# The second weight chunk of each slot is multiplied on GpSimd instead of VectorE

### What does this kernel compute?

```python
def fp4_quant_dequant(x):                       # blocks of 16 along the last axis
    scale = max(max|xb| / 6.0, 1e-12)
    q = _GRID[searchsorted(_MID, |xb / scale|)] * sign(xb / scale) * scale
gate, y = fp4_linear(xn, w_gate), fp4_linear(xn, w_up)
x = x + attention(xn) + fp4_linear(silu(gate) * y, w_down)
```

### What was edited?

GpSimd gets its own `w_divide`, which it runs for each slot's second chunk behind the layer norm's scales. Chunk by chunk, `quant` waits for the engine that multiplied. `wrc` becomes two buffers. On VectorE, the rounding and rescaling of the last slot's chunk move from before the attention output (`attend_out`) to behind it.

```diff
+BY_POOL = [c for j in range(NTT) for c in slot_chunks(j)[1:]]
...
+def nth(c):
...
+    if c in BY_POOL:
+        return BY_POOL.index(c)
+    return c - sum(1 for b in BY_POOL if b < c)
...
-    wrc = rr.place("wrc", [128, 64], F32)
-    xam, xrc = wam, wrc
+    wrc = [rr.place(f"wrc{i}", [128, 64], F32) for i in range(2)]
+    xam, xrc = wam, wrc[0]
...
                 # GpSimd
+                def w_divide(c):
+                    cw = CHUNKS[c][3]
+                    wr = blocks(wrow[c % 3][:, 0:cw])
+                    pool.wait_ge(w_rc.h, c + 1)
+                    w_vp.inc(pool.tensor_tensor(wr, wr, spread(wrc[c % 2][:, 0:cw // 16], cw // 16), ALU.mult))
...
+                    now = [c for c in slot_chunks(j) if c in BY_POOL]
+                    if len(now) == 2:
+                        w_divide(now[0])
                     if j < 2:
                         for e in normed_in(j):
                             norm_scale(e)
...
                     if j >= 2:
                         for e in normed_in(j):
                             norm_scale(e)
+                    if now:
+                        w_divide(now[-1])
...
                 # ScalarE, quant(c)
-                    act.wait_ge(w_v.h, c + 1)
+                    act.wait_ge((w_vp if c in BY_POOL else w_v).h, nth(c) + 1)
+                    if c >= 1:
+                        act.wait_ge(w_vh.h, c)
...
                 # VectorE, w_recip(c)
+                    if c - 2 in BY_POOL:
+                        dve.wait_ge(w_vp.h, nth(c - 2) + 1)
+                    w_rc.inc(dve.reciprocal(wrc[c % 2][:, 0:nb], wsc[c % 2][:, 0:nb]))
...
                 # VectorE, the slots
                     if now:
                         w_scale(now[0])
-                        w_round(now[0] - 1)
                     if j >= 1:
                         weight_sum(j - 1)
                     if now:
                         w_recip(now[0])
-                        w_rescale(now[0] - 1)
                     if j >= 1:
                         weight_recip(j - 1)
-                    if now:
+                    if now and now[0] not in BY_POOL:
                         w_divide(now[0])
                     if j >= 1:
                         attend_out(j - 1)
+                    if now:
+                        w_round(now[0] - 1)
+                        w_rescale(now[0] - 1)
...
                         w_rescale(now[0])
                         w_recip(now[1])
-                        w_divide(now[1])
+                        if now[1] not in BY_POOL:
+                            w_divide(now[1])
...
                     if j == NTT - 3:
+                        dve.wait_ge(w_vp.h, sum(1 for c in BY_POOL if c < CHUNK_END[j]))
                         x_pre(0)
...
+                        dve.wait_ge(w_vp.h, len(BY_POOL))
                         x_pre(1)
```

More of the change, by code:

```diff
@@ L331, in build_nc @@
         w_ld = [mksem(f"w_ld{i}") for i in range(3)]
-        w_am, w_sc, w_rc, w_v, w_k, w_vh, w_rnd, w_out = [
-            mksem("w_" + n) for n in ("am", "sc", "rc", "v", "k", "vh", "rnd", "out")]
+        w_am, w_sc, w_rc, w_v, w_vp, w_k, w_vh, w_rnd, w_out = [
+            mksem("w_" + n) for n in ("am", "sc", "rc", "v", "vp", "k", "vh", "rnd", "out")]
         w_tr = [mksem(f"w_tr{i}") for i in range(2)]
@@ L1106, in w_recip @@
                     dve.wait_ge(w_sc.h, c + 1)
-                    w_rc.inc(dve.reciprocal(wrc[:, 0:nb], wsc[c % 2][:, 0:nb]))
+                    if c - 2 in BY_POOL:
+                        dve.wait_ge(w_vp.h, nth(c - 2) + 1)
+                    w_rc.inc(dve.reciprocal(wrc[c % 2][:, 0:nb], wsc[c % 2][:, 0:nb]))
                 def w_divide(c):
@@ L1112, in w_divide @@
                     dve.wait_ge(w_rc.h, c + 1)
-                    w_v.inc(dve.tensor_tensor(wr, wr, spread(wrc[:, 0:cw // 16], cw // 16), ALU.mult))
+                    w_v.inc(dve.tensor_tensor(wr, wr, spread(wrc[c % 2][:, 0:cw // 16], cw // 16), ALU.mult))
                 def w_round(c):
```

### What did one profiled run look like?

One profiled execution on the slowest core, in us unless ns is written; L12 is line 12 of the kernel. 1 busy time (PEld: TensorE's weight loads), 2 busy tenths in 40 slices (PEclk: granted clock), 3 DMA queues, 4 the chain that ended last, 5 costly groups with the idle time before them and its releaser, 6 DMA issues.

```text
span 1534.2 us, 26956 instructions; the slowest of 8 cores (1523.5 to 1534.2 us)
## 1 busy us (share of the span) xinstructions
PE 1336.5 (87%) x9169; PEld 701.5 (46%) x9169; DVE 1177.8 (77%) x1505; ACT 862.8 (56%) x1114; POOL 387.1 (25%) x421
## 2 busy tenths in 40 slices
PE   1652798887788768699999999999999999999997
PEld 0322455555555534344444444444444444444443
DVE  4537887999999995488877877777777777778755
ACT  3534777777777755355455455555555555555542
POOL 5324444555555330011111111121111111111100
PEclk9966899999999989899999999999999999999999
DMA  8969467979999865935454444464454453454433
GB/s 204 215 172 227 155 213 208 236 221 206 224 226 237 213 155 135 193 90 138 94 111 119 102 106 116 104 109 111 104 112 108 105 120 99 108 119 98 99 82 97
DMA packets 251582, 225.96 MB, mean 147 GB/s; under 512 B 202932, under 2 KB 206644, under 8 KB 251192
## 3 DMA queue, kind: packets, MB, share of 16 engines
q1 hardware_dynamic: 222880, 140.02, 38.4%
q0 software_dynamic: 20640, 63.06, 19.5%
q10 hardware_dynamic: 7928, 21.17, 4.0%
HBM read 139.76 MB, written 44.08 MB: 120 GB/s over the span
## 4 chain that ended last, share of the span: by engine, by line
PE 64%; issue 10%; ACT 8%; DMA 8%; DVE 5%; SPq 2%; POOL 1%; ACTq 1%; DVEq 0%; POOLq 0%
PE acc L839 19%; PE psPV L820 19%; PE psS L811 14%; PE psT L811 5%; DMA Wv_sb<-Wqkv 3%; PE acc L686 2%; SPq L435 2%; ACT wki L850 2%; PE acc L672 2%; DMA xgk<-xin,xidx 1%; PE acc L740 1%; ACT po L935 1%; DVE atk L1183 1%; PE acc L659 1%; ACT wc L854 1%
## 5 line engine op out<-in xcount | busy, mean ns | idle before, releaser
L820 PE MATMUL psPV<-wuT,xqT 128*128 128x512 bf16 (+1 forms) x1536 | 335.6, 361 | 0.0
L839 PE MATMUL acc<-wdT,hqT 128*128 128x512 bf16 x1408 | 317.3, 382 | 17.0 <-DMA hqT<-hc 15.3
L811 PE MATMUL psS<-wgT,xqT 128*128 128x512 bf16 x1024 | 241.9, 379 | 0.0
L820 PEld LDWEIGHTS psPV<-wuT,xqT 128*128 128x128 bf16 x1536 | 150.3, 98 | 153.9
L839 PEld LDWEIGHTS acc<-wdT,hqT 128*128 128x128 bf16 x1408 | 138.3, 98 | 179.6 <-issue 22.4
L617 POOL DMA_DIRECT2D pp<-xin x32 | 35.1, 1098 | 629.8 <-DMA pp<-partial_dram 629.6
L1082 ACT COPY su<-psPV 128x512 f32<-128x512 f32 (+1 forms) x192 | 106.0, 552 | 151.0 <-PE psPV L820 148.3
L686 PE MATMUL acc<-xnT,Wq_sb 128*128 128x256 bf16 x1024 | 133.9, 296 | 53.3 <-ACT po L935 50.6
L811 PEld LDWEIGHTS psS<-wgT,xqT 128*128 128x128 bf16 x1024 | 100.1, 98 | 120.3
L686 PEld LDWEIGHTS acc<-xnT,Wq_sb 128*128 128x128 bf16 x1024 | 106.9, 106 | 86.2 <-issue 66.8
L1060 ACT ACTIVATE hki<-sg 128x1408 int16<-128x1408 f32 x64 | 87.7, 1371 | 93.6 <-DVE sg L1367 93.6
(11 more groups left out here) (107 smaller groups left out, 1991.8 us busy)
## 6 DMA issues: line engine op xcount, KB each, us to landing
partial_dram<-po ACTq DMA_DIRECT2D x32, 512.0 KB, 5.8
xb<-xin SPq DMA_DIRECT2D x32, 512.0 KB, 4.1
pp<-partial_dram SPq DMA_DIRECT2D x32, 512.0 KB, 3.8
pp<-xin POOLq DMA_DIRECT2D x32, 512.0 KB, 5.7
out<-pp SPq DMA_DIRECT2D x32, 512.0 KB, 2.6
wrow<-wg SPq DMA_DIRECT2D x22, 512.0 KB
wrow<-wu SPq DMA_DIRECT2D x22, 512.0 KB
wrow<-wd SPq DMA_DIRECT2D x16, 512.0 KB
```

What stands on the lines that cost most here:

```text
L811: m = pe.matmul(psG[g % 3][:, 0:iw], xqT[t % 2][:, k, :], wgT[half][:, k, i0:i0 + iw], start=(k == 0), stop=(k == NKC - 1))
L820: m = pe.matmul(psV[g % 3][:, 0:iw], xqT[t % 2][:, k, :], wuT[half][:, k, i0:i0 + iw], start=(k == 0), stop=(k == NKC - 1))
L839: m = pe.matmul(psD[oc], hqT[u % 3][:, k, :], wdT[:, HB * half + k, 512 * oc:512 * (oc + 1)], start=(half == 0 and k == 0), stop=(half == ...
```

### What were the times without the change?

| what | before |
|---|---|
| time, median of 3 | 1534.01 us (1533.52 to 1561.17) |
| the profiled execution: its time, its span | 1535.84 us, 1534.2 us |
| PE busy | 1336.5 us (87%) |
| DVE busy | 1177.8 us (77%) |
| ACT busy | 862.8 us (56%) |
| POOL busy | 387.1 us (25%) |
| chain that ended last | PE 64%, issue 10%, ACT 8%, DMA 8%, DVE 5% |

### What was predicted before the run?

VectorE bounds slots at 13.83 us; after the change a ScalarE-VectorE loop does: 11.6 plus 2.4 us gives 14.0, losing 2 or 3 us over 18 slots, about as much returned by the last slots: 1533 us, range 1516 to 1551.

### Faster or slower?

The edit hardly moved the run time (+0.5%).

| what | before | after |
|---|---|---|
| time, median of 6 runs each | 1534.22 us | 1542.87 us |
| ratio of the times, 95% interval | | 1.005 (1.0034 to 1.0066) |
| the profiled execution: its time, its span | 1535.84 us, 1534.2 us | 1543.79 us, 1542.1 us |

The change loses 0.5%, some 8 us. In some executions one die of the chip ran slower; the ratios leave these out, the last two experiments' rows are from the undisturbed die, and the last has no ratio.

A forecast was written before the change was run, and what follows sets the result against it.

The forecast's parts named there:

- The term for GpSimd: GpSimd's time D for the second chunk's multiply in attention: twice VectorE's, 2.4 us; break-even at 2.2 us.
- The prediction's loop: Attention slots: second multiply, ScalarE's quantizations (9.15 us), VectorE's rounding to reciprocals (2.16 us), hand-overs; 11.6 us plus the multiply.
- The attention output's earlier place shortens nothing: Attention slots: moving the attention output ahead of rounding and rescaling was to shorten nothing in the 11.6 us plus multiply loop.
- The 12.6 us that were to remain for VectorE: Attention slots from about 330 us: VectorE's slot of 13.83 us without its 1.22 us multiply.
- The outer slots: Last slots, with a shorter loop, return about 2 or 3 us; slots before 330 us last 14 to 16 us and stay.
- 22 us: Most the change could gain over some 18 attention slots from about 330 us, with VectorE's multiply taken off.

The follow-up runs named there:

- the last two experiments: The whole change with GpSimd multiplying only 256 columns: ratio 0.9941; and GpSimd's multiply without the reorder, on the kernel before: 1539.38 us, no ratio.

### Why was the prediction wrong?

The forecast was 1533 us, no loss to speak of, within 1516 to 1551 us; measured were 1542.87 us against 1534.22, a ratio of 1.005 (1.0034 to 1.0066). The time lies in the range, which is wide, but on the other side of the kernel before, and not by the mechanism that was forecast.

**The main cause.** The multiply left VectorE, where it was 1.2 of 13.83 us a slot, and went onto a path from VectorE's reciprocals to the row maximum after next: GpSimd's multiply, ScalarE's quantization, exponential and evictions, TensorE's queries and scores. In the trace before (L1107 reciprocals, L686 queries, L707 scores, L1158 row maximum):

```profile
343.08 0.55 DVE L1107 RECIPROCAL wrc<-wsc 128x64 f32<-128x64 f32 x1
...
351.08 3.65 PE L686 MATMUL acc<-xnT,Wq_sb 128*128 128x256 bf16 x32 [2.83 <-ACT po L935]
...
355.54 0.45 PE L707 MATMUL psS<-QT,Kb 64*64 64x64 bf16 x32
...
358.70 1.22 DVE L1158 TENSOR_REDUCE smax<-psS 128x16 f32<-128x1024 f32 x1
...
364.91 6.29 PE L686 MATMUL acc<-xnT,Wq_sb 128*128 128x256 bf16 x32 [3.70 <-ACT po L935]
```

Before, that path took 12.4 us with fast queries (343.63 to 355.99 us), worked out 14.0 with queries of 5.32 us (1.67 more than 3.65), and had 15.1 us (343.63 to 358.70). Now it has 13 us, a short slot, and takes 13.3 us with fast queries (the 15.9 measured, less 2.57; a slot that had them shows 13.5) and 15.9 with queries of 6.22 us. Slack that hid slow queries is gone, and about every second slot waits: 13.0 and mostly 15 to 16 us instead of 13.83 twice. The 13 slots from 331 us on took 182.1 us instead of 175.7 (median of eight cores), 6.3 of the some 8 us lost. With GpSimd's multiply cut from 1.93 to 0.62 us, which leaves three quarters of the chunk unmultiplied, and all else kept, the kernel was faster than before, 0.9941: the length of this multiply decides. The keys and values that GpSimd also gathers did not come late: on three cores no engine waited for them from 312 to 590 us after the change.

**TensorE's clock was uncovered, and somewhat worse.** On the eight cores from 310 us on, queries of over 4.5 us came 47 times before and 61 times after, of 150, and took 5.43 us on average before and 5.73 after. TensorE idles longer before them: 4.15 us in the long slot of the trace after, 2.83 us in the same slot before; on the eight cores it idled more than 3 us before the queries 26 times before and 59 times after. With extra matmuls that filled part of this idle time, 24 queries were slow; long slots with queries of 3.65 us took 13.8 us, with 5.32 us 15.1 and once 16.4 us. With those matmuls in both kernels the change costs 3.9 us in the 13 slots instead of 6.3, so some 2.4 us of the loss went with most of the slow queries; the whole kernel's ratio was 1.0023 (1.0003 to 1.0044). How the rest divides between clock and path was not settled.

**The term for GpSimd, taken as 2.4 us, was 1.93 us.** That is 1.58 times VectorE's 1.22. The prediction's loop runs from the second multiply through ScalarE's quantization of that chunk and of the next slot's first chunk to VectorE's rounding and reciprocals, 11.6 us plus the multiply; by that sum the slot is 13.5 us, a small gain. Measured it is 13.8 us in the long slot (345.92 to 359.72), since handing the chunk to GpSimd and on to ScalarE took 0.5 us and not 0.2. The Trainium skill (GPSIMD Engine Reference, 3.1) has 1.96 times VectorE's time for a float32 addition of two tensors at N = 2048; this multiply of 1024 columns, with its second operand spread over blocks of 16, does not agree.

**The step that failed is the loop that was called the limit.** The prediction followed ScalarE from the last slot's chunk to the current one's and back to the reciprocals, and stopped there. At 13.8 us that loop does bind VectorE, which waits 0.71 us on it in the long slot; by itself that would take the gain away, as 13.83 us was the slot before, and add no loss. The path through the queries' eviction and the scores, two slots long, was left out, and so was TensorE's clock in it, though queries of 5.3 to 6.3 us stood in the trace before. That path made the long slots mostly 15 to 16 us.

**"The attention output's earlier place shortens nothing" missed a cost.** The reorder alone lengthened VectorE's slot from 13.83 to 14.28 us without a wait for another engine: dependent instructions came to stand next or closer to each other, which is most of it. The kernel with it alone had a ratio of 1.002 (1.001 to 1.003). The 12.6 us that were to remain for VectorE became 13.0; without the reorder a short slot took 12.5. But with GpSimd's multiply and without the reorder the 13 slots took 182.1 us (177.0 to 183.8), on the whole no better than the whole change: VectorE then waits 1.28 us for the last chunk.

**The outer slots came out in part as forecast.** The last five took 69.0 to 70.3 us against 69.2 to 69.7, so the 2 to 3 us that they were to return did not come: VectorE waited there 2.29 us once for cell centres and 2.25 us once for GpSimd's multiply. Those before 330 us stayed but for some 1.2 us in the 10th to 12th (14.16, 14.46 and 14.16 us to 15.08, 14.12 and 14.73). Of the 18 slots from 330 us on that the prediction counted as bound by VectorE, eleven lasted 13.7 to 13.9 us in the trace before, so 22 us was too high a bound for the gain.

### What carries over to other kernels?

Work that is moved off the busiest engine still has its consumer: before counting the freed time, follow the consumer to where it comes back to that engine, over as many iterations as the path needs, and compare its length with the shorter iteration that is left. A path hidden under a busy engine may hold slow stretches that show nothing until the engine is relieved; take its length from its slowest iteration. On VectorE, an instruction that reads the result of the one before it costs some 0.2 us more than with an independent one between them (here it starts 0.10 us behind the other's end, where independent ones overlap by 0.08).

### What did the runs show of the hardware?

- GpSimd's two-input float32 multiply, its second operand spread over blocks of 16, took 1.93 us for 128x1024 and 0.62 us for 128x256, some 1.7 ns for each added column ((1.93 - 0.62) / 768).
- GpSimd's 128x1 power took 0.57 us by itself and 1.42 us where VectorE's rescale of two SBUF operands ran (344.46 against 344.22 to 345.45 us in the change's trace). The Trainium skill (SBUF — State Buffer, Who interferes with whom) says that such a VectorE instruction contends with a GpSimd instruction that reads SBUF; the trace agrees.
